# The projection f as three products of rounded float32r halves per chunk, in a graph attention kernel

**Profiler page.** One profiled execution on the slowest core, in us unless ns is written; L12 is line 12 of the kernel. 1 busy time (PEld: TensorE's weight loads), 2 busy tenths in 40 slices (PEclk: granted clock), 3 DMA queues, 4 the chain that ended last, 5 costly groups with the idle time before them and its releaser, 6 DMA issues.

```text
span 159.9 us, 2681 instructions; the slowest of 8 cores (157.9 to 159.9 us)
## 1 busy us (share of the span) xinstructions
PE 148.7 (93%) x1011; PEld 100.4 (63%) x1011; DVE 132.2 (83%) x225; ACT 105.1 (66%) x125; POOL 67.9 (42%) x47
## 2 busy tenths in 40 slices
PE   0699999999999999999999999999999999999960
PEld 0345555555555555579999998899855555564430
DVE  0378676798999998889969999999999999972872
ACT  3000535886999999999949688989599594121041
POOL 1000499741455677777750533399100005700121
PEclk9999999999999999999999999999999999999997
DMA  4999999999997863432640788322021000000014
GB/s 108 263 299 330 327 332 318 340 312 352 314 316 241 256 199 92 124 107 57 209 131 4 200 200 265 126 66 88 0 66 70 0 0 0 0 4 0 0 66 148
DMA packets 8075, 25.30 MB, mean 158 GB/s; under 512 B 896, under 2 KB 1024, under 8 KB 7936
## 3 DMA queue, kind: packets, MB, share of 16 engines
q1 hardware_dynamic: 8016, 25.11, 50.5%
q10 hardware_dynamic: 48, 0.03, 0.1%
HBM read 24.29 MB, written 0.85 MB: 157 GB/s over the span
## 4 chain that ended last, share of the span: by engine, by line
PE 81%; DVE 10%; issue 3%; DMA 3%; POOLq 0%; POOL 0%
PE ps L960 11%; PE ps L956 11%; PE ps L957 11%; PE ps L993 9%; PE ps L912 9%; PE ps L995 9%; PE ps L994 9%; PE ps L930 7%; PE ps L1072 5%; DMA S<-fq 3%; DVE S L724 2%; DVE S L718 2%; DVE ps L691 1%; DVE ps L669 1%; DVE ps L736 1%
## 5 line engine op out<-in xcount | busy, mean ns | idle before, releaser
L993 PE MATMUL ps<-S,V 128*128 128x208 f16 (+1 forms) x152 | 43.3, 285 | 0.4 <-DVE S L724 0.4
L994 PE MATMUL ps<-S,V 128*128 128x208 f16 (+1 forms) x152 | 43.2, 284 | 0.0
L995 PE MATMUL ps<-S,V 128*128 128x208 f16 (+1 forms) x152 | 43.2, 284 | 0.0
L956 PE MATMUL ps<-qs,xs 128*128 128x416 f16 (+1 forms) x136 | 40.6, 298 | 0.0
L960 PE MATMUL ps<-qs,xs 128*128 128x416 f16 (+1 forms) x136 | 40.6, 298 | 0.0
L957 PE MATMUL ps<-qs,xs 128*128 128x416 f16 (+1 forms) x136 | 40.6, 298 | 0.0
L365 POOL TENSOR_TENSOR xs<-V,xs 128x1024 f16<-128x1024 f32 x13 | 27.7, 2135 | 17.3 <-ACT xs L406 17.3
L370 POOL TENSOR_TENSOR V<-v,V 128x1024 f16<-128x1024 f32 x8 | 17.3, 2167 | 16.8 <-ACT V L424 16.8
L912 PE MATMUL ps<-S 128*128 128x416 f32 x32 | 14.2, 610 | 5.3 <-DMA S<-fq 5.3
L403 ACT ACTIVATE V<-V,sc 128x1024 f32<-128x1024 f32 x13 | 14.8, 1140 | 6.0 <-DVE sc L564 6.0
L993 PEld LDWEIGHTS ps<-S,V 128*128 128x128 f16 x152 | 14.9, 98 | 5.8 <-DVE S L724 1.5
(11 more groups left out here) (94 smaller groups left out, 236.0 us busy)
## 6 DMA issues: line engine op xcount, KB each, us to landing
v<-x_nat SPq DMA_DIRECT2D x13, 512.0 KB, 5.2
adj_t<-adjT SPq DMA_DIRECT2D x13, 416.0 KB, 7.4
V<-xT SPq DMA_DIRECT2D x7, 512.0 KB, 13.8
V<-xT SPq DMA_DIRECT2D x3, 1024.0 KB, 20.2
S<-fq SPq DMA_DIRECT2D x4, 465.0 KB, 7.3
S<-WgT SPq DMA_DIRECT2D x4, 256.0 KB, 10.3
W_n<-W SPq DMA_DIRECT2D x1, 1024.0 KB, 21.2
xs<-x_rows SPq DMA_DIRECT2D x3, 256.0 KB, 3.2
```

Source lines behind the costliest of these rows:

```text
L956: nc.tensor.matmul(dst[:, j, :], x_hi, q_high, start=(k == 0), stop=False)
L993: nc.tensor.matmul(dst, x_hi, w_hi, start=(t == 0 and lo == 0), stop=False)
L994: nc.tensor.matmul(dst, x_hi, w_lo, start=False, stop=False)
L995: last = nc.tensor.matmul(dst, x_lo, w_hi, start=False, stop=(t == T - 1))
```

**Timings so far.**

| | us |
|---|---|
| median time of 3 runs (range) | 162.05 (161.82 to 162.14) |
| time of the profiled execution | 161.9 |
| its span, slowest core (all cores) | 159.9 (157.9 to 159.9) |
| TensorE busy | 148.7 (93%) |
| VectorE busy | 132.2 (83%) |
| ScalarE busy | 105.1 (66%) |
| GpSimd busy | 67.9 (42%) |
| chain that ended last, shares | PE 81%, DVE 10%, issue 3%, DMA 3% |

**Reference program.**

```python
f = x @ Wf + bf
g = x @ Wg + bg
e = relu(f @ g.T)
scores = where(adj > 0, e, NEG)
attention = softmax(scores, axis=1)
out = layernorm(x + attention @ (x @ W + bW), axis=-1)
```

**Patch.** f is computed from rounded halves. For each chunk ScalarE rounds x.T and Wf together to float32r (the high halves), VectorE subtracts the high half of x.T from x.T and GpSimd that of Wf from Wf (the low halves, float32r too). TensorE then makes high times high, high times low and low times high: 12 matmuls for a chunk where there were four, 48 in place of 16. They wait for ScalarE's copy (`fq_hi`) and then for the two differences (`xq_lo`, `Wf_lo`), where they waited for the DMA. The buffer `fq_r` is new. All else is unchanged.

```diff
--- before.py
+++ after.py
@@ -18,6 +18,7 @@
 ACT = mybir.ActivationFunctionType
 AX = mybir.AxisListType
 F32 = mybir.dt.float32
+F32R = mybir.dt.float32r
 F16 = mybir.dt.float16
 BF16 = mybir.dt.bfloat16
 I32 = mybir.dt.int32
@@ -89,6 +90,8 @@
             return ctx.enter_context(nc.semaphore(name))
 
 
+        with nc.sbuf_tensor("fq_r", [P, 2, KC, NQ + D], F32R) as rounded:
+            fq_r = rounded
         xs = sb("xs", [P, T, 2, D], F16)
 
         V = sb("V", [P, T, 2, D], F16)
@@ -133,6 +136,8 @@
         y = xs_flat[:, Y_AT:Y_AT + NR * D].rearrange("p (h d) -> p h d", h=NR)
         bWs = xs_flat[:, Y_AT + NR * D:Y_AT + (NR + 1) * D]
         u_s = qs
+        xq_r, Wf_r = fq_r[:, :, :, 0:NQ], fq_r[:, :, :, NQ:NQ + D]
+        fq_hi32 = fq_r[:, 0, :, :].bitcast(F32)
 
         neg_bg = sb("neg_bg", [P, KC], F32)
         X_STAT = 0
@@ -172,6 +177,7 @@
                                                              sem("ones_ready"), sem("half_ready"))
 
         fbg_parts = sem("fbg_parts")
+        fq_hi, xq_lo, Wf_lo = sem("fq_hi"), sem("xq_lo"), sem("Wf_lo")
         nbg_ready, fbg_ready, f_done, f_ready = sem("nbg_ready"), sem("fbg_ready"), sem("f_done"), sem("f_ready")
         q_done, q_hi, q_lo, nb_done, nb_ready = sem("q_done"), sem("q_hi"), sem("q_lo"), sem("nb_done"), sem("nb_ready")
 
@@ -349,6 +355,11 @@
                                     pattern=[[-1, P]], channel_multiplier=1).then_inc(ident_ready, 1)
             nc.gpsimd.memset(neg_half[:, :], -0.5).then_inc(half_ready, 1)
 
+            for k in range(KC):
+                pool.wait_ge(fq_hi, k + 1)
+                nc.gpsimd.tensor_tensor(Wf_r[:, 1, k, :], Wf_s[:, k, :], fq_hi32[:, k, NQ:NQ + D],
+                                        ALU.subtract).then_inc(Wf_lo, 1)
+
             pool.wait_ge(nbg_ready, 1)
             for k in range(KC):
                 pool.wait_ge(f_ready, k + 1)
@@ -456,8 +467,10 @@
                 act.wait_ge(exp_done, n + 1)
                 nc.scalar.activation(weights(unit, 0), halved(e, unit), ACT.Copy, scale=PSCALE).then_inc(att_hi, 1)
 
+            for k in range(KC):
+                act.wait_ge(f_in[k], 16)
+                nc.scalar.copy(fq_r[:, 0, k, :], fq_s[:, k, 0:NQ + D]).then_inc(fq_hi, 1)
             for m in range(KC):
-                act.wait_ge(f_in[m], 16)
                 act.wait_ge(f_done, m + 1)
                 nc.scalar.activation(f32[:, m, :], ps[:, F_BANK + m, 0:NQ], ACT.Identity,
                                      bias=bf_c[:, m:m + 1]).then_inc(f_ready, 1)
@@ -628,6 +641,9 @@
                 dve.wait_ge(f_in[k], 16)
                 amax(stat(XQ_STAT + k), xq_s[:, k, :])
                 amax(stat(WF_STAT + k), Wf_s[:, k, :])
+                dve.wait_ge(fq_hi, k + 1)
+                nc.vector.tensor_tensor(xq_r[:, 1, k, :], xq_s[:, k, :], fq_hi32[:, k, 0:NQ],
+                                        ALU.subtract).then_inc(xq_lo, 1)
             nc.vector.tensor_scalar(neg_bg[:, :], bg_c, -1.0, None, ALU.mult).then_inc(nbg_ready, 1)
             link(nc.vector.tensor_reduce(peak[:, Q_JOIN, 3:4], bf_c, AX.X, ALU.max, apply_absolute_value=True))
             wg_max(0)
@@ -907,10 +923,17 @@
         def _(pe):
 
             for k in range(KC):
-                pe.wait_ge(f_in[k], 16)
+                pe.wait_ge(fq_hi, k + 1)
                 for m in range(KC):
-                    last = nc.tensor.matmul(ps[:, F_BANK + m, 0:NQ], Wf_s[:, k, m * P:(m + 1) * P], xq_s[:, k, :],
-                                            start=(k == 0), stop=(k == KC - 1))
+                    nc.tensor.matmul(ps[:, F_BANK + m, 0:NQ], Wf_r[:, 0, k, m * P:(m + 1) * P], xq_r[:, 0, k, :],
+                                     start=(k == 0), stop=False)
+                pe.wait_ge(xq_lo, k + 1)
+                pe.wait_ge(Wf_lo, k + 1)
+                for m in range(KC):
+                    dst, columns = ps[:, F_BANK + m, 0:NQ], slice(m * P, (m + 1) * P)
+                    nc.tensor.matmul(dst, Wf_r[:, 0, k, columns], xq_r[:, 1, k, :], start=False, stop=False)
+                    last = nc.tensor.matmul(dst, Wf_r[:, 1, k, columns], xq_r[:, 0, k, :], start=False,
+                                            stop=(k == KC - 1))
                     if k == KC - 1:
                         last.then_inc(f_done, 1)
```

**Estimate beforehand.** The prediction took TensorE to bound the kernel: f ends near 17.1 us instead of 19.4, 2.3 us less, and 0.3 us off for later full pace leaves 2.0 us less, 160.1 us, range 158.9 to 161.5 us.

**Effect.** The edit hardly moved the run time (-0.44%).

The kernel with the change takes 161.06 us against 162.09 us before (medians of the executions taken together). The ratio is 0.9956 with a 95% interval of 0.9938 to 0.9974: faster by 0.44%, or 0.7 us, with an interval of 0.4 to 1.0 us. I had forecast 2.0 us. (Two of the six executions before were in the chip's slower state, 187 us; they are in the median but not in the ratio.) The profiled execution took 161.07 us, and its slowest core spans 159.2 us (161.9 and 159.9 before).

What follows compares the result with a forecast made beforehand.

Steps and rivals of the forecast that it cites:

- The mechanism: On TensorE, which works almost without a gap from f's first chunk: time saved in f moves everything behind it.
- f's matmuls, 48 float32r for 16 float32: In f on TensorE: a 416-column float32r matmul costs what a float16 one does, 0.18 us, 0.35 us at half pace.
- TensorE starts about 1.0 us later: At the start of f: TensorE waits for ScalarE's rounding, about 0.97 us, and starts at 6.3 us, not 5.3.
- 0.3 for doubt: In f on TensorE: 0.3 us taken off the gain because full pace may come later after the later start.
- wait for the first difference: In f: VectorE's four differences, about 0.6 us each, were to fall into its waits for the chunks.
- scores wait for q: Behind f: q and scores move up together; low halves of x, about 2 us slack on GpSimd, may clip a few tenths.
- The rival in the forecast: In f: a float32r matmul takes two passes, f ends near 25.4 us, kernel about 168 us; chance of slower 0.13.
- full pace at the same time as before: In f on TensorE: full pace at the same 10.9 us, 13 matmuls done by then, 35 remaining in 6.1 us.

**Why the prediction was right in direction and wrong in size.**

**The main cause of the gain.** The kernel is faster because f costs TensorE less. 16 float32 matmuls of two records at 0.349 us are 11.2 us of work at full pace, and 48 float32r matmuls at 0.188 us are 9.0 us, 2.15 us less. The forecast took the direction from this, and TensorE's nearly unbroken work carried it: what the scores gained at their start (0.98 us on the slowest cores) was still there at the last store. A run with the late start but the old float32 arithmetic has a mean span of 159.95 us, the changed kernel 158.50 us: with nearly the same start the new arithmetic gives 1.45 us, and 1.8 us without the longer closing barrier that the change brings.

**What failed in the forecast.** The mechanism was right; sizes were off, and no single one explains the 1.3 us between 2.0 us and the measured 0.7. In the forecast's own terms (us; shown: from the traces and the runs, for the mean of the cores):

| term | forecast | shown |
|---|---|---|
| f's matmuls, 48 float32r for 16 float32 | 2.8 less | 2.3 less |
| TensorE starts about 1.0 us later | 0.8 more (0.5, and 0.3 for doubt) | 1.0 more |
| wait for the first difference | 0 | 0.2 more |
| scores wait for q | 0 ("a few tenths" as a possibility) | 0.15 more |
| closing barrier | 0 | 0.35 more |
| sum | 2.0 less | 0.6 less |

In the first row 2.15 us are the work at full pace; the rest is that in the half-pace stretch a float32r matmul takes 0.35 us, less than twice 0.188. The mean span fell by 0.49 us and the time by 0.7 us (0.4 to 1.0). Several of these terms come from one execution, so that the sum comes as close as this is in part luck.

**The largest term that was mis-sized: a float32r matmul is not as cheap as a float16 one.** The forecast took a price from float16 rows at full pace, 0.18 us in its text and 0.175 us in its sum, which makes 8.4 us of f's 11.2. It is 0.188 us, since its weight load takes 0.19 us (float16: 0.10) and loads follow one another without a gap. For the some 35 matmuls at full pace this is 0.5 us; at half pace both cost 0.35 us, as forecast. With the halves in float16 and all else equal the spacing was 0.175 us and q began 0.7 us earlier, by an estimate 0.15 us of it because half pace was shorter in that execution. The Trainium skill says in "TensorE: Matmul & The Clock Gate", section "Weight-path perf modes", that the fast weight load is off for FP32 input. These rows show float32r loading at the pace of float32, 0.19 us for either. The rival in the forecast, two passes for a float32r matmul and 168 us, is refuted by the 0.188 us.

**The premise that failed: full pace at the same time as before.** The forecast had TensorE start 1.0 us later, behind ScalarE's copy (0.96 us, as predicted), but reach full pace at the same 10.9 us. A start at half pace then costs only half; 0.3 us were added for doubt. In fact the rise moves with the start. On the mean of the cores f starts at 5.74 us instead of 4.68, and the first load at full pace at 10.61 us instead of 9.25. With the late start alone, and float32 matmuls as before, the mean span grew by 0.96 us (the time by 0.4 to 1.05). With the first of the four chunks left in float32 TensorE starts 0.8 us earlier than in the changed kernel, and the mean span is 0.65 us less, 0.30 us beside the 0.35 us of the closing barrier. Over 48 cores of six kernels half pace lasts 2.9 to 6.4 us, whenever f starts. Without the 0.3 us for doubt, which turned out to be needed, the forecast would have been 2.3 us. The Trainium skill, "TensorE: Matmul & The Clock Gate", section on the HAM clock gate, describes this gate as half rate, 1.2 GHz, until the engine has been busy, then 2.4 GHz. These traces agree in the two paces, 416 columns in 0.35 and 0.175 us.

**0.35 us are lost after all the work is done.** The forecast did not look there. Two semaphore instructions of GpSimd in the closing barrier are 0.43 us apart instead of 0.08 on every core. Four one-column memsets on GpSimd, added to the kernel before, bring the same 0.43 us and 0.37 us of mean span. Three more semaphores do not, and neither do three subtractions on GpSimd where the changed kernel has four. So four more GpSimd instructions are enough to bring it; by what mechanism, and whether it is their number that counts, is open.

**VectorE's differences do not all fall into its waits.** The first one took 1.67 us on all eight cores, not 0.6; GpSimd's subtraction of the same chunk had begun 0.05 us before it and ran 1.27 us. Where the two overlap little, VectorE took 0.57 to 0.64 us. TensorE had 0.4 us without work, at half pace, some 0.2 us. The Trainium skill, "SBUF — State Buffer", section "Who interferes with whom", has the rule: a VectorE instruction with two SBUF inputs and a GpSimd instruction that reads SBUF exclude each other, and the first to issue keeps the ports. The rows agree roughly: what is left of GpSimd's 1.27 us and VectorE's own 0.57 would be 1.79 us, and 1.67 was measured. I ran nothing that separates the two engines here, so this term is read from the traces and not tested.

**The shift is clipped at q on some cores.** The forecast looked for this in the low halves of x on GpSimd. It was ScalarE: q waits there behind the split of the second pair of x tiles. That split starts late where GpSimd's addition of 832 columns had begun before a four-column operation of VectorE, which then took 1.39 and 1.79 us in place of 0.17 to 0.58. Two of eight cores lost 0.57 us each, 0.14 us on the mean. With the float16 halves it was seven of eight, and about half of that kernel's 0.7 us lead was lost again.

**What to carry to other kernels.**

An operation put ahead of an engine's first work is paid in full, even if the engine then runs at half pace: price it as a shift of everything behind it, the rise to full pace too, and compare it with what the new arithmetic saves. Price a matmul by the larger of its stream and its weight load, each from a row of that type, and after a shift ask which engine queue holds the next result behind work that waits for a third engine. Look at the last two microseconds of both traces as well, since a few instructions more can change the closing barrier.

**What I had not expected of the hardware.**

- One float32r pass streams like float16, but its weight load takes 0.19 us at full pace against 0.10 us for float16, and then it sets the spacing: 0.188 us for 416 columns.
- The half pace at the start lasts 2.9 to 6.4 us on single cores, whether TensorE starts at 4 or at 6 us. The granted-clock column reads 1.00 there only because the trace has no clock record yet; its first record and the first load at full pace agree within 0.25 us on 48 cores.
- Four one-column GpSimd instructions near the front lengthen GpSimd's closing barrier from 0.077 to 0.43 us on all eight cores; three subtractions there do not.
- VectorE's subtraction of 416 columns takes 0.57 to 1.68 us, longest where it starts just behind a GpSimd instruction. Even a four-column VectorE operation took 1.79 us, against 0.17 us at the least, beside a GpSimd addition of 832 columns that had started 0.20 us earlier, as the timeline of core 5 of the kernel after shows:

```profile
21.69 1.95 POOL L369 TENSOR_TENSOR S<-S 128x832 f32<-128x832 f32 x1
...
21.89 1.79 DVE L586 TENSOR_SCALAR sc<-sc 128x4 f32<-128x4 f32 x1
```
